# A two-layer decoder on one core: the first mixture's first units, the cross attention's keys and values, and the last experts' parts are put elsewhere

**Profile.** One profiled execution on the slowest core, in us unless ns is written; L12 is line 12 of the kernel. 1 busy time (PEld: TensorE's weight loads), 2 busy tenths in 40 slices (PEclk: granted clock), 3 DMA queues, 4 the chain that ended last, 5 costly groups with the idle time before them and its releaser, 6 DMA issues.

```text
span 708.0 us, 12918 instructions
## 1 busy us (share of the span) xinstructions
PE 637.7 (90%) x4686; PEld 447.8 (63%) x4686; DVE 463.8 (66%) x1001; ACT 431.2 (61%) x995; POOL 244.6 (35%) x204
## 2 busy tenths in 40 slices
PE   5988888888888898799999999999989969999994
PEld 2435665555556777555667687777656647777773
DVE  6888999999998798554477756564476852114113
ACT  4978989989894467322247476665577734333331
POOL 1049879889787243100012211111234530000000
PEclk9989999999999799889999999999989999999998
DMA  8023332232310380000000000000000000000000
GB/s 245 28 83 111 98 114 83 98 99 97 104 60 1 152 352 2 2 0 1 1 1 1 1 1 2 1 1 1 1 1 2 2 2 0 1 1 16 1 1 15
DMA packets 14801, 31.59 MB, mean 45 GB/s; under 512 B 2339, under 2 KB 5267, under 8 KB 14227
## 3 DMA queue, kind: packets, MB, share of 16 engines
q1 hardware_dynamic: 14739, 30.77, 13.1%
HBM read 29.98 MB, written 0.79 MB: 43 GB/s over the span
## 4 chain that ended last, share of the span: by engine, by line
PE 59%; issue 13%; ACT 12%; DVE 12%; POOL 3%; DMA 0%; POOLq 0%; DVEq 0%; ACTq 0%
PE ps L1745 50%; ACT ps L1552 4%; ACT w_f L1563 3%; DVE arena L873 3%; PE ps L1841 3%; ACT arena L1552 1%; PE ps L2003 1%; ACT arena L1563 1%; PE ps L2276 1%; PE ps L2156 1%; DVE ps L866 1%; PE ps L2157 1%; DVE arena L1257 1%; PE ps L1924 1%; POOL arena L1433 1%
## 5 line engine op out<-in xcount | busy, mean ns | idle before, releaser
L1745 PEld LDWEIGHTS ps<-w_f,arena 128*128 128x128 f32 (+2 forms) x1064 | 110.0, 172 | 45.6 <-issue 35.9
L1745 PE MATMUL ps<-w_f,arena 128*128 128x128 f32 (+2 forms) x1064 | 117.9, 278 | 3.4 <-DVE arena L1269 1.5
L873 DVE TENSOR_TENSOR_SCAN arena<-ps,w_f 128x1024 f32<-128x1024 f32 x48 | 107.6, 2271 | 1.8 <-issue 1.5
L1601 ACT ACTIVATE arena<-ps 128x512 f32<-128x512 f32 (+4 forms) x140 | 66.6, 504 | 47.5 <-PE ps L1745 18.9
L1738 ACT ACTIVATE arena<-ps,cols 128x512 f32<-128x512 f32 x64 | 43.6, 686 | 64.3 <-PE ps L1745 64.3
L1841 PE MATMUL ps<-consts,arena 128*128 128x128 f32 x384 | 56.9, 280 | 24.0 <-ACT w_f L1563 14.5
L1745 PE MATMUL ps<-arena 77*32 77x128 f32 (+7 forms) x808 | 72.1, 345 | 1.5 <-issue 0.7
L1096 DVE SCALAR_TENSOR_TENSOR arena<-ps,arena 128x128 f32<-128x128 f32 x64 | 18.0, 344 | 81.1 <-PE ps L1745 81.1
L1841 PEld LDWEIGHTS ps<-consts,arena 128*128 128x128 f32 x384 | 43.3, 142 | 42.6 <-ACT w_f L1563 21.7
L1745 PE MATMUL ps<-x_kv_input_t,w_f 128*128 128x512 f32 x128 | 66.4, 604 | 0.3 <-DVE small L1281 0.3
L1563 ACT ACTIVATE w_f<-ps,c_by_token 128x256 f32<-128x256 f32 x144 | 58.4, 471 | 12.5 <-PE ps L1841 11.9
(11 more groups left out here) (285 smaller groups left out, 1234.5 us busy)
## 6 DMA issues: line engine op xcount, KB each, us to landing
w_f<-b_c_rows SPq DMA_DIRECT2D x48, 256.0 KB, 3.2
w_f<-in_w_f SPq DMA_DIRECT2D x1, 4548.0 KB
arena<-b_c_rows SPq DMA_DIRECT2D x16, 256.0 KB, 3.4
w_f<-in_w_f SPq DMA_DIRECT2D x1, 3072.0 KB, 10.2
rows<-in_rows SPq DMA_DIRECT2D x1, 1216.0 KB, 11.6
w_m<-in_w_x SPq DMA_DIRECT2D x1, 1024.0 KB, 13.1
w_m<-in_w_m SPq DMA_DIRECT2D x1, 576.0 KB, 5.7
residual<-in_x SPq DMA_DIRECT2D x2, 256.0 KB, 3.1
```

Of the source, the lines that this page charges most:

```text
L873: dve.tensor_tensor_scan(HB[n % RING].rearrange("p c n -> p (c n)")[:, way], decay[:, way], added[:, way], 0.0, ALU.mult, ALU.add).then_in ...
L1601: act.activation(dst, src, func, **k).then_inc(*L_["act"].did(step, n))
L1745: return pe.matmul(out_, lhs, rhs, start=start, stop=stop, **k)
```

**Starting point.**

| what | value |
|---|---|
| time, median of 3 (lowest, highest) | 710.06 us (708.35, 710.71) |
| profiled execution, its own time | 709.9 us |
| span of the profile | 708.0 us |
| PE, DVE, ACT, POOL busy | 637.7, 463.8, 431.2, 244.6 us |
| PE, DVE, ACT busy in 0 to 60 us (projections, scan's start) | 56.14, 39.42, 45.34 us |
| PE, DVE, ACT busy in 60 to 200 us (scan) | 119.52, 134.05, 125.53 us |
| PE, DVE, ACT busy in 200 to 300 us (scan's end, cross attention) | 84.35, 81.20, 60.65 us |
| PE, DVE, ACT busy in 300 to 580 us (first mixture to last attention) | 267.26, 209.04, 202.16 us |
| PE, DVE, ACT busy in 580 to 708 us (last experts) | 118.33, 29.62, 45.29 us |

**Computes.**

```python
# layer 0
x = x + bidirectional_mamba(layernorm(x))           # 256 channels, 16 states, scan over 128 tokens, two directions
x = x + cross_attention(layernorm(x), ctx)          # 16 heads of 8, rotary positions
# first mixture: 8 experts, all computed, two best weighted
logits = xf @ Wg; top_w, top_i = top_k(logits, 2); combine = one_hot(top_i) * softmax(top_w)
h, g = xf @ W1[e], xf @ W2[e]                       # 128 -> 256
x = x + sum_e combine[e] * ((silu(h) * g) @ W3[e])  # 256 -> 128
# layer 1
x = x + self_attention(layernorm(x))
x = x + latent_attention(ctx, layernorm(x))
# last block: convolution, attention, layernorm, then 8 experts, all weighted by a softmax
h = relu(x @ w1[e] + b1[e])                         # 128 -> 512
moe = sum_e probs[e] * (h @ w2[e] + b2[e])          # 512 -> 128
x = x_in + layernorm(x + moe)
```

**Modification.** Four hidden pairs and two output units of the first mixture become steps of the cross attention's table (`f0_hg`, `f0_y`, `f0_silu`, `f0_act`). The keys and values of the cross attention are computed after the scan's first rows. GpSimd makes the first three states' products by channel halves. The layernorms of the scan's output and of the end become two fused passes. The last experts run in parts of 4, 2 and 2 batches. All tables of times are new.

```diff
 X0_TIMES, "pe":
-        "wo": (57.1, 57.97, 62.49, 64.19, 74.41, 75.91, 76.79, 82.07),
-        "xt2": (67.27, 84.73),
-        "gate": (69.07, 86.21),
+        "wo": (51.8, 52.72, 54.2, 55.3, 67.61, 69.09, 75.96, 81.38),
+        "xt2": (60.47, 84.03),
+        "gate": (62.5, 85.75),
+        "f0_hg": (79.66, 81.65, 86.85, 88.57),
+        "f0_y": (84.66, 90.29),
...
+        F1_PARTS = [range(0, 4), range(4, 6), range(6, 8)]
+        f1_units = [(p, e, c) for p in range(len(F1_PARTS)) for e in range(E1) for c in range(4)]
...
 VectorE
+            def f0_gate(k):
+                dve.wait_ge(*f0_at("act", "silu", k))
+                f0_after(dve, "pe", "y", k - 3)
+                return dve.tensor_tensor(ACTB[:, k % 3, :], ACTS[:, k % 3, :], bank(2 * (k % 2) + 1), ALU.mult)
...
+                elif step == "f0_act":
+                    f0_gate(n).then_inc(*S.did("f0_act", n))
...
+            f0_gate(2).then_inc(*S.did("f0_act", 2))
             dve.wait_ge(top_exp, 1)
...
-                dve.tensor_tensor(FIN[:, 4 * h:4 * h + 4, :], xa, x_, ALU.add).then_inc(*S.did("fin", h))
+                for b in bs:
+                    i = dve.scalar_tensor_tensor(XA[:, b, :], XA[:, b, :], MV[:, b, 0:1], row("ln2_g"), ALU.subtract, ALU.mult)
+                i.then_inc(*S.did("g", p))
+                dve.wait_ge(*S.at("g", p))
+                dve.wait_ge(*F["pool"].at("rstd", p))
+                for b in bs:
+                    i = dve.scalar_tensor_tensor(FIN[:, b, :], XA[:, b, :], RS[:, b:b + 1], X[:, b, :], ALU.mult, ALU.add)
+                i.then_inc(*S.did("fin", p))
...
 GpSimd
+            for k in range(3):
+                first_b_times_u(k, 0)
             pool.wait_ge(*mdve.at("du1", 1))
             for k in range(3):
-                b_times_u(k)
+                first_b_times_u(k, 1).then_inc(bu_pool, 1)
...
 ScalarE
             z_part(1, 1)
-            act.wait_ge(*mpe.at("kt0"))
-            (two copies to KT0)
+            u_part(1, 0)
+            low_and_bc(0)
             act.wait_ge(*mdve.at("rope8"))
             act.activation(SMALL[:, 5, :, 0:4], SMALL[:, 3, :, 0:4], ACT.Sin).then_inc(*mact.did("sin"))
-            u_part(1, 0)
-            low_and_bc(0)
-            act.wait_ge(*mpe.at("v0"))
-            (two copies to V0)
             u_part(1, 1)
             delta(0, 0)
...
             act.activation(CTM[:, :, :, :].rearrange("p d b s -> p (d b s)"), bank(4), ACT.Copy).then_inc(*mact.did("c_tok"))
+            (two copies to KT0)
+            x0_values(1)
             for k, n in enumerate(straight):
...
                 decay(n + 2)
+                if k == 0:
+                    x0_values(0)
                 decay(n + 3)
                 scale(first, 0)
                 scale(first, 1)
                 if n + 4 in straight:
+                    decay(n + 4)
                     scale(first + 1, 0)
-                    decay(n + 4)
                     decay(n + 5)
...
+                elif step == "f0_silu":
+                    silu(n).then_inc(*S.did("f0_silu", n))
...
 TensorE
-            for g in range(2):
-                i = mm(bank(g)[:, 0:4 * M], X0K, CTXT[:, 4 * g:4 * g + 4, :].rearrange("p b m -> p (b m)"))
-            i.then_inc(*mpe.did("kt0"))
...
-            for b in range(B):
-                i = mm(PS[0:M, 4 + b // 4, (b % 4) * D:(b % 4 + 1) * D], CTXT[:, b, :], X0V)
-            i.then_inc(*mpe.did("v0"))
...
+            pe.wait_ge(*mdve.at("x0_bo"))
+            for g in range(2):
+                i = mm(PS[:, 1 + 4 * g, 0:4 * M], X0K, CTXT[:, 4 * g:4 * g + 4, :].rearrange("p b m -> p (b m)"))
+            i.then_inc(*mpe.did("kt0"))
+            pe.wait_ge(bu_done, 1)
+            x0_values(1)
+            pe.wait_ge(*mact.at("kt0"))
+            x0_values(0)
...
+                elif step == "f0_hg":
+                    hidden0(n).then_inc(*S.did("f0_hg", n))
+                elif step == "f0_y":
+                    if n == 0:
+                        pe.wait_ge(*DV.at("o", B - 1))
+                    expert0(n).then_inc(*S.did("f0_y", n))
...
-            hidden0(0)
```

More of the change, by code:

```diff
@@ new lines @@
+        "mv": (7.63, 10.89, 29.24, 32.11),
+        "var": (8.04, 11.29, 30.16, 33.07),
+        "xn": (9.61, 12.56, 32.4, 34.84),
+        "y": (11.39,),
+        "rope_a": (13.22, 26.98, 38.44, 46.76),
+        "rope": (14.43, 28.2, 39.65, 49.86),
+        "mx": (19.71, 19.29, 20.54, 20.12, 24.26, 23.84, 25.09, 24.68, 33.58, 33.17, 34.42, 34, 40.89, 40.47,
+            41.72, 41.31, 48.61, 48.19, 49.44, 49.03, 56.13, 55.71, 56.97, 56.55, 62.55, 62.13, 62.96, 64.79,
+            70.84, 70.42, 71.67, 71.26),
@@ L167 @@
+        "act": (None, None, None, 2.42, 5.11, 6.83, 8.99, 13.53, 14.62, 19.82, 20.45, 23.72, 30.45, 27.63, 33.89,
+            34.52, 37.8, 40.62, 44.5, 46.45, 50.76, 51.69, 57.66, 58.29, 63.3, 64.7, 70.31, 71.03, 75.78, 77.05,
+            80.55, 85.7),
     },
@@ L605, in units, with before, moe_steps @@
             return [(h, e, c) for h in range(2) for e in range(E0) for c in range(n)]
-        def moe_steps(name, n, ahead, first, act_unit, second, half):
-            us = units(n)
-            hidden = [("hg",) + u for u in us]
+        F1_PARTS = [range(0, 4), range(4, 6), range(6, 8)]
+        f1_units = [(p, e, c) for p in range(len(F1_PARTS)) for e in range(E1) for c in range(4)]
+        def before(p, e):
+            return divmod(p * E1 + e - 1, E1)
+        def moe_steps(name, ahead, first, second, half):
+            hidden = [("hg",) + u for u in f1_units]
             pe = list(first["pe"]) + hidden[:ahead]
             dv = list(first["dve"])
-            for i, u in enumerate(us):
+            for i, (p, e, c) in enumerate(f1_units):
                 pe += hidden[i + ahead:i + ahead + 1]
-                pe.append(("y",) + u[:2] if u[2] == n - 1 else ("yp",) + u)
+                pe.append(("y", p, e) if c == 3 else ("yp", p, e, c))
                 pe += second["pe"].get(i, [])
-            a = [k for i, u in enumerate(us) for k in second["act"].get(i, []) + [(act_unit,) + u]]
-            prev = None
-            for u in us:
-                if u[2] == n - 1:
-                    if prev is not None:
-                        dv.append(("acc",) + prev)
-                        if prev[1] == E0 - 1:
-                            dv += [(k, 0) for k in half]
-                    prev = u[:2]
-            dv.append(("acc",) + prev)
-            dv += [(k, 1) for k in half]
+            a = [k for i, u in enumerate(f1_units) for k in second["act"].get(i, []) + [("relu",) + u]]
+            for p in range(len(F1_PARTS)):
+                for e in range(E1):
+                    dv.append(("acc", p, e))
+                dv += [(k, p) for k in half]
             return {"pe": Steps(sem(f"pe_{name}"), pe),
@@ L637, in decoder_kernel, with f0_at, f0_after @@
         f0 = timetable(sem, "f0", F0_TIMES, later)
-        top_exp, routed, hidden_first = sem("f0_top_exp"), sem("f0_routed"), sem("f0_hidden_first")
+        def f0_at(e, step, k):
+            early = x0[e]
+            return early.at("f0_" + step, k) if ("f0_" + step, k) in early.order else f0[e].at(step, k)
+        def f0_after(engine, e, step, k):
+            if k >= 0:
+                engine.wait_ge(*f0_at(e, step, k))
+        top_exp, routed = sem("f0_top_exp"), sem("f0_routed")
         route = Steps(sem("f0_route"), [("other0",), ("at0",), ("first0",), ("hot0",), ("other1",), ("not0",), ("at1",), ("first1",), ("hot1",)])
@@ L647, in decoder_kernel @@
             ("wo", b) for b in range(4, B)] + [("tail", 1)]
-        f1 = moe_steps("f1", 4, 3, {
+        f1 = moe_steps("f1", 3, {
             "pe": [], "act": [("gexp",)],
             "dve": [(k,) for k in ("gmx", "gsub", "gsum", "grz", "prob", "b", "b2")],
-            "pool": [("rstd", 0), ("rstd", 1)]}, "relu", {"pe": {1: [("pt",)], 2: [("b2",)]}, "act": {5: [("pt",)]}},
-            ("stats", "mv", "var", "xn", "g", "fin"))
+            "pool": [("rstd", p) for p in range(len(F1_PARTS))]}, {"pe": {1: [("pt",)], 2: [("b2",)]}, "act": {5: [("pt",)]}},
+            ("stats", "mv", "var", "g", "fin"))
         def overlapped(e, functions):
@@ L720, in _ @@
             sp.dma_start(WF1[:, :], w_f1).then_inc(ld_w2, 16)
-            for h in range(2):
-                sp.wait_ge(*f1["dve"].at("fin", h))
-                sp.dma_start(out[4 * h:4 * h + 4].rearrange("b t c -> t b c"), FIN[:, 4 * h:4 * h + 4, :]).then_inc(stored, 16)
-            sp.wait_ge(stored, 32)
+            for p, bs in enumerate(F1_PARTS):
+                own = slice(bs[0], bs[-1] + 1)
+                sp.wait_ge(*f1["dve"].at("fin", p))
+                sp.dma_start(out[own].rearrange("b t c -> t b c"), FIN[:, own, :]).then_inc(stored, 16)
+            sp.wait_ge(stored, 16 * len(F1_PARTS))
         @block.vector
@@ L933, in softmax_step @@
                        .then_inc(*S.did("sub", k))
+            def f0_gate(k):
```

(241 more changed lines are left out.)

263 lines of the change are left out of this document (123 added, 140 removed), and 217 rows, old and new, of tables (A1_TIMES, G1_TIMES, X0_TIMES, X1_TIMES).

**Estimate beforehand.** Three places with three limits; TensorE's full queue bounds from the cross attention's last gate to the second layer's attention. 710.1 − 7 (first mixture) − 1.5 (scan's start) − 3.3 (end) − 1 (rest) is about 697 us, range 690 to 704.

**Effect.** Run time went down by 2.3%.

| | before | after |
|---|---|---|
| time, median (lowest, highest) | 709.53 us (708.35, 710.71) | 693.74 us (691.92, 694.91) |
| profiled execution, its own time | 709.9 us | 691.92 us |
| span of the profile | 708.0 us | 690.1 us |

The ratio is 0.9774, 95% interval 0.9756 to 0.9792: 15.8 us less by the medians. The execution that was profiled after is the fastest of its four, so the two traces differ by 17.9 us, about 2 us more than the medians. Of the table ahead of the prediction some busy times differ from the trace of the kernel before, which has 48.27, 46.74 and 41.95 us for PE, DVE and ACT in 0 to 60 us, 172.34 and 157.77 us for DVE and ACT in 300 to 580 us, and 29.52 us for DVE in 580 to 708 us.

What follows compares the result with a forecast made beforehand.

Steps and rivals of the forecast that it cites:

- 4.45 us less about 1: Cross attention's last steps: two hidden layers and one output unit fill TensorE's gaps; 4.45 us leave its full queue, about 1 returns.
- the clock: First mixture's first hidden layer, 3.76 us at the low clock: with a busier TensorE ahead, some 2 us more go.
- The routing then runs behind matmuls that are ready: First mixture: the routing no longer holds up TensorE, which removes a further 1.5 us of waiting.
- the forecast's sum of about 7 us: First mixture in all: work moved into the gaps, faster first hidden layer and less routing wait, about 7 us.
- The scan's start: VectorE waited 2.48 us for ScalarE's step sizes; key and value copies leaving the queue ahead give back perhaps 1.5 us.
- The end: After TensorE's last work: two batches instead of four, normalisation off the chain, a fused pass; about 3.3 us less.
- The rest: The rest of the new order of steps, taken as worth 1 us.
- The way to a slower time: Low-clock hidden layers push the chain, ScalarE table changes, stalled first states, worse later orders: 713 us; slower given 0.04.

**Why the prediction was right, and where it missed.**

The forecast was 697 us in a range of 690 to 704, almost surely faster; measured were 693.74 us against 709.53.

**Main cause.** Four hidden pairs and two output units of the first mixture, with their silu and products, were put ahead of the cross attention's last gate and of the routing. In the kernel before, this alone (with the folded bias rows added later) gave 702.65 us against 710.16; taken out of the changed kernel, it cost 6.3 of the 15.8 us. The traces say where: from the gate to the last experts it is 273.2 to 273.8 us in the four kernels with the units moved, 281.8 in the kernel before, 281.0 with the units put back. The gain has two parts. The forecast named one rightly: needed matmuls go into the 1.48 and 2.21 us that TensorE waited for the last attention output and for the last layernorm. It gave 4.45 us less about 1. The difference between the units moved (702.65 us) and the same order of silu and products with the units still behind the gate and thrown-away matmuls in the gaps (705.88 us) is 3.2 us, give or take about 2; in the traces the stretch from the gate on is 4.7 us shorter. So the 4.45 us are not shown to be too many.

**The step that did not hold by itself: the clock.** The forecast counted 2 us for the first hidden pair, which took 3.76 us at the low clock and would run at full pace once TensorE was kept busy. It does: with the gaps filled by matmuls that are thrown away the granted clock from 298 to 305 us was 1.00 instead of 0.50, which is the 2.4 instead of the 1.2 GHz level, and the pair took 1.96 us. But that kernel took 710.0 us against 710.16 before. TensorE reached the next wait sooner and idled 2.32 us for the first product, whose silu waited for VectorE's routing and folded bias rows; behind this idle time the granted clock was down again (0.66 from 305 to 310 us, 0.88 before), and the third and fourth pair took 5.40 us. On the clock, the Trainium skill's page "TensorE: Matmul & The Clock Gate" (section "What's actually happening") says a gate sets it by how busy the engine has been. The trace agrees: 1.38 us busy of 5 went ahead of 0.50, 4.50 of 5 ahead of 1.00.

**The term that goes with it.** "The routing then runs behind matmuls that are ready" was set at 1.5 us. In a kernel with the same filled gaps the first silu and products were put ahead of the routing, and besides this only the place changed where the folded rows are made and added: the time fell from 710.0 to 705.88 us. These 4.1 us are the other part of the main cause. They hold the wait and the clock together: the 2.32 us of idle time are gone, and the third and fourth pair take 3.55 us instead of 5.40, 1.85 less. So the 2 and the 1.5 us of the forecast come as one gain of about 4, of which the faster clock alone gave nothing. What the silu and products give with the gaps left idle was not run, so the split of the 4.1 us rests on the trace. That the forecast's sum of about 7 us is near the 7.5 measured is partly luck: it added as two independent gains what comes only because the change does both.

**The scan's start.** Forecast 1.5 us, from ScalarE's copies of keys and values leaving the queue ahead of the step sizes. Right: with keys and values put back the kernel took 695.37 us, 1.6 us more, and VectorE's 2.48 us wait for ScalarE was there again (0.75 after). The two times alone are not apart beyond their intervals; the traces are, where the last four states of the scan begin 1.3 to 2.3 us later than in three kernels with keys and values moved. That the same work would fit into the first states held too. A further 1.4 us between the first and the last states came with the new order there or with GpSimd's products by halves; the run with keys and values put back keeps both, and which of them gave it is not shown.

**The end.** Forecast 3.3 us; the traces show 3.7 us from the last sum on. With the fused passes and the last experts in two parts instead of three, these 9.1 us became 7.8, and with three parts 5.4: 1.3 us come from the fused passes and 2.4 from the smaller last part. By the times the smaller last part is worth 1.8 us (695.51 against 693.74 us), which alone is not clear of the noise. That half-width hidden layers cost little held: from the first hidden layer to the last sum the last experts take 118.2 to 118.7 us in five traces with two parts and 118.5 to 118.8 in three with three parts.

**The rest.** Forecast 1 us. In the traces the cross attention ahead of its last heads is 3.2 us shorter. It has the two fused passes of the scan's layernorm and a new order of steps; neither was tried alone, so which one gave it stays open. The new tables for the blocks behind the first mixture gave nothing that can be seen: with the tables kept and only the units put back, the stretch from the gate to the last experts is 281.0 us against 281.8 before. Of the 8.6 us that it lost in the kernel after, 8.4 are there once the first four units are through (15.7 us from the gate on before; 12.6 after, of which 5.3 went into three further hidden pairs).

**The way to a slower time** did not come. The forecast gave it as 713 us: hidden pairs at the low clock in the gaps, ScalarE's table changes, and keys and values that stall the first states. The pairs in the gaps ran at 1.9 to 2.0 us, not 3.76. The scan was not stalled: from its first to its last four states it is 1.4 us shorter. ScalarE does change its table for the routing's exponential and back, 1.28 us each time, and TensorE does not wait for it: from 293 to 306 us it has no idle time. The Trainium skill's page "ScalarE: Activation LUTs" (section "What ACT_TABLE_LOAD costs") gives about 1283 ns for the load and a drain of about 1380 ns beside it. The trace has the load; the drain these rows do not show: the exponential begins 0.02 us behind its load, which begins 0.02 us behind the silu ahead of it. ScalarE in the kernel after:

```profile
...
296.51 1.28 ACT L1672 ACT_TABLE_LOAD   x1
...
297.81 0.22 ACT L1672 ACTIVATE small<-small 128x8 f32<-128x8 f32 x1
298.04 1.28 ACT L1637 ACT_TABLE_LOAD   x1
...
```

**What to carry to other kernels.**

Where a serial tail of one stage meets a full queue of the next, move the next stage's first units into the tail together with the steps on other engines that let the queue go on; the matmuls ahead of the gate were worth 3.2 us here, and the silu and products ahead of a 4 us chain of small VectorE steps 4.1 (each known to about 2 us). Before a slow stretch of TensorE is counted as a gain, look what it waits for next: with the clock raised alone TensorE here met a wait of 2.32 us, the clock was low again behind it, and nothing was gained. For a last stage, a smaller last part takes the fixed chain behind it down (2.4 us in the traces) and cost nothing here that stands out from the scatter of the traces, about 0.6 us.

**What was not expected of the hardware.**

A stretch of 7 us behind the gate ran at a granted clock of 1.00 instead of 0.50, and the time did not move (710.0 us against 710.16): TensorE idled 2.32 us, and the next 5 us ran at 0.66 instead of 0.88. Halving the width of the moving data from 512 to 256 columns in half of the last experts doubled their hidden matmuls, and the last experts took 118.5 us against 118.2, within the scatter of the traces with either width. A table load of 1.28 us on ScalarE was followed by its first function after 0.02 us.
